# A metaformer of convolution and expert stages on one core: third and fourth convolution rewritten per image, attention products reordered

### What does this kernel compute?

```python
for k in range(4):
    x = x + conv_k(_ln_c(x))     # _ln_c: normalise over the 64 channels, eps 1e-6
    t = tokens(x); t = t + ffn_k(_ln_t(t)); x = images(t)   # top-2 experts of 8, 8, 16, 8
```

```python
def _L2_conv_ref(x, W, bias):              # EPS = 1e-8, p = 256 places
    dots = jnp.einsum('bcp,bcq->bpq', xf, xf)
    norms = jnp.sqrt(jnp.sum(xf * xf, axis=1))
    denom = jnp.maximum(norms[:, :, None] * norms[:, None, :], EPS)
    sim = jnp.square(jax.nn.relu(dots / denom))
    tx = jnp.einsum('oc,bcq->boq', W, xf) + bias[None, :, None]
    out = jnp.einsum('bpq,boq->bop', sim, tx)

def _L3_conv_ref(x, conv_w, conv_b, bn_gamma, bn_beta):
    x_norm = jnp.linalg.norm(x.reshape(b, -1), axis=1)       # one number per image
    cos = einsum(x.reshape(b, hw, c) / x_norm, x.reshape(b, c, hw) / x_norm)
    s = jnp.maximum(cos, 0.0) ** 2
    t = jnp.einsum('oc,bchw->bohw', conv_w, x) + conv_b
    t = batch_norm(t, over=(0, 2, 3)) * bn_gamma + bn_beta   # all 16 images together
    y = jnp.einsum('bnm,bmc->bnc', s, jnp.maximum(t, 0.0).reshape(b, hw, c))
```

### What does the change do?

Third convolution: everything is per image, in slots like those of attention, with no loop. GpSimd normalises (`c2_norm`): beside the inverse root of the variance it takes a second root, of the squared length, and writes each token twice, normalised and with length one. TensorE transposes both copies at once (L1631), computes the dots of either (L1644), the linear part (L1653) without its bias, and the outputs (L1664). The cosine is now the smaller of the unit-length dots and 1e8 times the others (`bounds`, `least`), which does the same as the division by a floored denominator. VectorE adds the bias (`linear`). The diagonal matrix, the product with it and the four scalings by inverse products are gone.

Fourth convolution: one pass. The normalisation of a quarter is a set of steps, `c3_ln`, and for quarters 0 to 2 they stand in the expert stage before, in five new lines of `WHEN`; the fourth comes at the stage's start. The batch mean and variance are computed from the 64 x 65 Gram matrix of the normalised tokens (with a column of ones) in 32 matmuls (L1822) and two products with the convolution's weights (L1828, L1829). The norm of an image comes from the variances (`norms`). Then slots of one image: outputs of image j-5, transposes of j+2, convolution of j-4, dots of j+1. The scaling by the inverse norm goes from the rectifying to the last add (`inv_all`, L1955). The squares have eight buffers, the outputs one bank as before.

Attention: `weigh`, `to_tokens` and `to_channels` and their partners on ScalarE and VectorE get another place or lead.

```diff
@@ WHEN, expert stage 2 @@
-         centre=(None, None, 9, 25), norm=(None, None, 10, 26)),
+         centre=(None, None, 9, 25), norm=(None, None, 10, 26), ln_stats=(24, 40, 56, None), ln_moments=(25, 41, 57, None),
+         ln_scale=(27, 42, 58, None), ln_centre=(28, 43, 59, None), ln_norm=(29, 44, 60, None)),
@@ ffn_dve, extras and end @@
-        for sb, step in due(l, i, "rank", "hits", "combine", "add", "stats", "moments"):
+        for sb, step in due(l, i, "rank", "hits", "combine", "add", "stats", "moments", "ln_stats", "ln_moments"):
...
-            c2_stats(dve, m, s, 0)
-        else:
-            c3_stats(dve, m, s, 0)
+            for i in range(4):
+                c2_stats(dve, m, s, i)
@@ ffn_pool, end @@
     elif l == 1:
-        c2_inverse(pool, m, s, 0)
-    elif l == 2:
-        c3_inverse(pool, m, s, 0)
+        c2_norm(pool, m, s, 0)
+        c2_norm(pool, m, s, 1)
@@ attention: TensorE, ScalarE, VectorE @@
-    c1_slots([(lambda i: by_query(i, 0), 2), (tokens, 3), (max_rows, 1), (weigh, -1),
-              (lambda i: by_key(i, 0), 0), (to_tokens, -1), (project, 3), (lambda i: by_query(i, 1), 2), (to_channels, -1),
+    c1_slots([(lambda i: by_query(i, 0), 2), (tokens, 3), (max_rows, 1),
+              (lambda i: by_key(i, 0), 0), (to_tokens, -2), (project, 3), (to_channels, -2),
+              (lambda i: by_query(i, 1), 2), (weigh, -1),
               (lambda i: by_key(i, 1), 0), (values, 3), (outputs, -2)], also)
...
-    c1_slots([(tokens, 3), (max_rows, 1), (lambda i: exps(i, 0), 0), (queries_keys, 3), (channels, -1), (lambda i: exps(i, 1), 0),
+    c1_slots([(tokens, 3), (max_rows, 1), (lambda i: exps(i, 0), 0), (queries_keys, 3), (channels, -2), (lambda i: exps(i, 1), 0),
...
-    c1_slots([(lambda i: maxima(i, 0), 2), (add, -3), (with_pads, -1), (stats, 4), (normalise, -1),
-              (lambda i: maxima(i, 1), 2), (values, 3), (with_padding, 2)], also)
+    c1_slots([(lambda i: maxima(i, 0), 2), (add, -3), (normalise, -2), (stats, 4),
+              (lambda i: maxima(i, 1), 2), (with_pads, -1), (values, 3), (with_padding, 2)], also)
@@ third convolution: GpSimd's normalisation; slots of TensorE, ScalarE, VectorE, GpSimd @@
+def c2_norm(pool, m, s, i):
...
+    wait_apart(pool, m, s.c2_mv, i + 1)
+    pool.tensor_scalar(m.veps[:, 0:2], m.mv[:, k:k + 2, 1], 1e-6, 1.0, ALU.add, ALU.mult)
+    o.then(pool.tensor_scalar(m.veps[:, 2:4], m.mv[:, k:k + 2, 1], float(C), 1e-30, ALU.mult, ALU.max))
+    pool.tensor_tensor(m.rstd[:, 0:4], m.veps[:, 0:4], m.minus_half[:, 0:4], ALU.pow)
+    o.then(pool.tensor_tensor(m.xc[:, 0:2, :], m.X[:, 2 * i:2 * i + 2, :], bcast(m.mv[:, k:k + 2, 0:1], [P, 2, C]),
+                              ALU.subtract))
...
+    for a in range(2):
+        ins = pool.tensor_tensor(m.an[:, i % 2, :, a, :], m.xc[:, 0:2, :],
+                                 bcast(m.rstd[:, 2 * a:2 * a + 2].unsqueeze(2), [P, 2, C]), ALU.mult)
...
+    c2_slots([(tokens, 2), (dots, 1), (linear, 0), (outputs, -1)], also)
...
+        act.activation(m.relu[:, i % 2, :], m.ps[:, 2 + 2 * (i % 2), :], ACT.Relu, scale=1e8).then_inc(s.c2_relu, 1)
...
+    c2_slots([(bounds, 0), (features, 2), (squares, 0)], also)
...
+        dve.scalar_tensor_tensor(m.least[:, i % 2, :], m.ps[:, 3 + 2 * (i % 2), :], 0.0, m.relu[:, i % 2, :],
+                                 ALU.max, ALU.min).then_inc(s.c2_least, 1)
...
+    c2_slots([(least, 0), (linear, 0), (add, -1), (stats, 5)], also)
...
+    c2_slots([(norm, 3)], also)
@@ fourth convolution: slots of TensorE, ScalarE, VectorE @@
+    def outputs(i):
+        pe.wait_ge(s.c3_sq, i + 1)
+        pe.wait_ge(s.c3_tr, i + 1)
+        if i > 0:
+            pe.wait_ge(s.c3_added, i)
...
+    for sb in range(SUPERS - 1):
+        gram(sb)
+    c3_slots([(outputs, -5), (tokens, 2), (conv, -4), (dots, 1)], also)
...
+    c3_slots([(places, 2), (rectified, -4), (relu, 1)], also)
...
+    c3_slots([(square, 1), (add, -5)], also)
```

More of the change, by code:

```diff
@@ L1149, in ffn_pool @@
     for i in range(U):
-        for sb, step in due(l, i, "scale", "centre", "norm"):
+        for sb, step in due(l, i, "scale", "centre", "norm", "ln_scale", "ln_centre", "ln_norm"):
             if step == "scale":
@@ new lines, in c2_pool, with norm, also, c3_ln @@
+def c2_pool(pool, nc, m, s):
+    def norm(i):
+        if i >= 2:
+            c2_norm(pool, m, s, i)
+    scale, centre, norm_tokens = ffn_pool_norm(pool, m, s, 2)
+    def also(j):
+        if j == 7:
+            scale(0)
+        elif j == 8:
+            centre(0)
+            norm_tokens(0)
+    c2_slots([(norm, 3)], also)
+def c3_ln(m, s, eng, o):
+    def stats(sb):
+        for t in range(ST):
+            ins = eng.bn_stats(m.stats[:, t, :], m.X[:, sb * ST + t, :])
+        o.then(ins)
+    def moments(sb):
+        for t in range(ST):
+            ins = eng.bn_aggr(m.mv3[:, sb * ST + t, :], m.stats[:, t, :])
+        ins.then_inc(s.c3_mv, 1)
+    def scale(sb):
+        eng.wait_ge(s.c3_mv, sb + 1)
+        at = slice(sb * ST, sb * ST + ST)
+        o.then(eng.tensor_scalar(m.veps[:, :], m.mv3[:, at, 1], 1e-6, 1.0, ALU.add, ALU.mult))
+        o.then(eng.tensor_tensor(m.rstd3[:, at], m.veps[:, :], m.minus_half[:, :], ALU.pow))
+    def centre(sb):
+        at = slice(sb * ST, sb * ST + ST)
+        o.then(eng.tensor_tensor(m.xc[:, :, :], m.X[:, at, :], bcast(m.mv3[:, at, 0:1], [P, ST, C]), ALU.subtract))
+    def norm(sb):
+        at = slice(sb * ST, sb * ST + ST)
+        eng.tensor_tensor(m.normal[:, at, 0:C], m.xc[:, :, :], bcast(m.rstd3[:, at].unsqueeze(2), [P, ST, C]), ALU.mult)\
+            .then_inc(s.c3_xn, 1)
+    return stats, moments, scale, centre, norm
@@ L1979, in c3_pool @@
 def c3_pool(pool, nc, m, s):
     o = m.pool_order
-    with o.turns(PAIRS - 1, 1) as p:
-        c3_inverse(pool, m, s, p + 1)
+    _, _, scale, centre, norm = c3_ln(m, s, pool, o)
+    scale(SUPERS - 1)
+    centre(SUPERS - 1)
+    norm(SUPERS - 1)
     pool.wait_ge(s.c3_bmv, 1)
-    o.then(pool.tensor_scalar(m.bveps[:, :], m.bmv[:, 1:2], 1e-5, 1.0, ALU.add, ALU.mult))
     pool.tensor_tensor(m.brstd[:, :], m.bveps[:, :], m.minus_half[:, 0:1], ALU.pow).then_inc(s.c3_brstd, 1)
@@ L2001, in prepare_pe @@
     pe.transpose(m.ps[0:C, 6, 3 * C:4 * C], m.nat[0:C, 4, 0:C], m.ident[0:C, 0:C])
-    for k, (slot, n) in enumerate(((6, 65), (7, 64))):
+    for k, (slot, n) in enumerate(((6, 64), (7, 64))):
         pe.transpose(m.ps[0:n, 6, (5 + k) * C:(6 + k) * C], m.nat[0:C, slot, 0:n], m.ident[0:C, 0:C])
```

664 lines of the change are left out of this document (312 added, 352 removed), and 5 rows, old and new, of the table SEMS.

### What did one profiled run look like?

How to read it: one execution, slowest core, us unless ns; L and a number is a source line. 1 busy time by engine, 2 the same in 40 slices (tenths; PEclk the granted TensorE clock), 3 DMA queues, 4 the chain that set the end, 5 groups by cost and what they waited for, 6 DMA issues and landing times.

```text
span 1096.7 us, 16813 instructions
## 1 busy us (share of the span) xinstructions
PE 888.8 (81%) x5406; PEld 412.6 (38%) x5406; DVE 574.0 (52%) x1939; ACT 443.7 (40%) x800; POOL 379.8 (35%) x453
## 2 busy tenths in 40 slices
PE   4867777896888988887778877889999988668895
PEld 1222222221555656553225655223333324442221
DVE  6787764543444444534656555356464456344542
ACT  3212114653345454443442223234343334656552
POOL 0343433555323222243440020543534422014532
PEclk9787777998589798895895666899999995788977
DMA  9400002222000000001340000322223200002421
GB/s 180 65 18 8 7 9 80 79 91 66 1 2 2 2 2 2 2 2 59 107 147 0 0 0 16 121 73 85 80 81 91 80 1 0 0 1 78 130 78 66
DMA packets 48629, 52.43 MB, mean 48 GB/s; under 512 B 18774, under 2 KB 27114, under 8 KB 48554
## 3 DMA queue, kind: packets, MB, share of 16 engines
q1 hardware_dynamic: 47530, 50.43, 16.9%
q0 software_dynamic: 1024, 1.05, 0.5%
HBM read 49.75 MB, written 1.70 MB: 47 GB/s over the span
## 4 chain that ended last, share of the span: by engine, by line
PE 60%; DVE 17%; issue 9%; POOL 7%; ACT 4%; DMA 1%; SPq 1%; DVEq 1%; POOLq 0%; ACTq 0%
PE ps L772 16%; PE ps L777 10%; PE ps L1260 5%; PE ps L327 4%; PE ps L1305 3%; PE ps L1613 2%; PE ps L1255 2%; DVE code L475 2%; DVE best L471 2%; PE ps L1232 2%; PE ps L1595 2%; POOL work L1140 2%; PE ps L1586 1%; PE ps L714 1%; POOL frstd L1085 1%
## 5 line engine op out<-in xcount | busy, mean ns | idle before, releaser
L772 PE MATMUL ps<-xT,wall 64*128 64x512 f32 x576 | 172.3, 680 | 7.0 <-ACT work L891 3.3
L777 PE MATMUL ps<-work,down 128*64 128x512 f32 x576 | 164.1, 650 | 9.0 <-POOL work L1128 8.3
L1007 DVE TENSOR_TENSOR work<-aq,ps 128x512 f32<-128x512 f32 x128 | 82.2, 684 | 106.9 <-PE ps L772 105.6
L891 ACT ACTIVATE work<-ps,b1t 128x512 f32<-128x512 f32 x160 | 100.4, 685 | 79.7 <-PE ps L772 79.5
L1121 POOL TENSOR_TENSOR work<-xT,cwb 128x512 f32<-128x512 f32 x64 | 81.4, 1274 | 125.2 <-PE ps L772 97.4
L886 ACT ACTIVATE aq<-ps 128x512 f32<-128x512 f32 x128 | 69.4, 594 | 123.8 <-PE ps L772 123.8
L1140 POOL TENSOR_TENSOR work<-work 128x512 f32<-128x512 f32 x56 | 71.1, 1269 | 87.4 <-DVE work L1033 85.1
L772 PEld LDWEIGHTS ps<-xT,wall 64*128 64x128 f32 x576 | 54.0, 204 | 112.0 <-issue 106.2
L1033 DVE SCALAR_TENSOR_TENSOR work<-ps,b1t,cwb 128x512 f32<-128x512 f32 x64 | 47.9, 748 | 82.8 <-PE ps L777 68.5
L772 PE MATMUL ps<-work,wall 64*128 64x512 f32 x256 | 74.2, 656 | 11.8 <-POOL work L1121 6.5
L777 PEld LDWEIGHTS ps<-work,down 128*64 128x64 f32 x576 | 30.0, 140 | 98.0 <-issue 39.0
(11 more groups left out here) (229 smaller groups left out, 1541.8 us busy)
## 6 DMA issues: line engine op xcount, KB each, us to landing
cwb<-weight_rows SPq DMA_DIRECT2D x320, 128.0 KB, 3.0
wall<-in_L_ffn_w_dram SPq DMA_DIRECT2D x4, 512.0 KB, 10.5
wall<-in_L_ffn_W_dram SPq DMA_DIRECT2D x4, 256.0 KB, 9.5
out_dram<-tokens SPq DMA_DIRECT2D x8, 128.0 KB, 1.7
tokens<-in_x_dram SPq DMA_DIRECT2D x1, 896.0 KB, 5.6
ak<-in_L_conv_emb_dram SPq DMA_DIRECT2D x2, 256.0 KB
down<-in_L_ffn_W_dram SPq DMA_DIRECT2D x2, 256.0 KB
down<-in_L_ffn_w_dram SPq DMA_DIRECT2D x1, 512.0 KB
```

The source lines that it names most:

```text
L772: ins = pe.matmul(m.ps[:, bank + half, :], m.wall[r, at + g * P:at + (g + 1) * P], x[r, :], start=True, stop=True)
L777: ins = pe.matmul(m.ps[half * C:half * C + C, bank, :], m.down[l][:, n % G, :], m.hid[:, n % 3, half, :], start=start, stop=True, skip_gro ...
L891: act.activation(m.hid[:, n % 3, half, :], m.ps[:, 2 * (n % 2) + half, :], ACT.Gelu, bias=bias)\
L1007: dve.tensor_tensor(m.hid[:, n % 3, half, :], m.silu[:, n % 2, half, :], m.ps[:, 2 + half, :], ALU.mult)\
```

### How long did it take before?

| | |
|---|---|
| three timed runs | 1092.54, 1095.7, 1098.52 us; median 1095.7 |
| the execution with the profile | 1098.47 us, its span 1096.7 us |
| granted TensorE clock, mean | 0.823 |
| PE / PE weight load | 888.8 us (81%) / 412.6 us (38%) |
| DVE / ACT / POOL | 574.0 (52%) / 443.7 (40%) / 379.8 (35%) |
| the chain that ended last | PE 60%, DVE 17%, issue 9%, POOL 7%, ACT 4% |

### What was predicted before the run?

In the third convolution TensorE's chain of groups was taken to bound, at half clock; in the fourth, two passes and waits. 1098.5 - 30 - 3 + 1 + 2 = 1068.5, less 2.8: 1066 us; range 1052 to 1080, with most of two rivals 1042 to 1088.

### Faster or slower?

The kernel now needs 3.5% less time.

The changed kernel takes 1058.15 us (four runs, 1049.48 to 1060.23) against 1094.12 before (four runs, 1091.95 to 1098.52). That is 36 us less by the medians. The ratio is 0.9646, 95% interval 0.9611 to 0.968, which is some 39 us. The forecast was 1066, its range 1042 to 1088. The execution with the profile took 1056.99, its span 1055.2, with a mean granted clock of 0.843 (before 0.823).

The account below looks back on a forecast made before the run.

Parts of the forecast that it names:

- Third convolution, -30: Third convolution: 60.5 us (upper clock) or 87.5 (lower) against 102.9, so -42 or -15; -30 taken between.
- a bit more than half: Third convolution: the share of the new slots taken to run at the upper clock level, giving -30 us.
- the router's wait: Third convolution: TensorE waits behind the router's normalisation in GpSimd's queue; 6 us in all at upper level, 1 at lower.
- Start of expert 2, -3: Expert stage after the third convolution: GpSimd's first scaling begins at the barrier, not 6 us behind; 0 to -6, middle taken.
- The moved quarters, +1: Expert stage before the fourth convolution: takes in three quarters of its normalisation; +1 us, bounds 0 and +5.
- Fourth convolution, +2: Fourth convolution in one pass: 78 us (upper clock) or 97 (lower) against 90, so -12 or +7; +2 taken.
- The ring: Fourth convolution slot: dots, rectify, square, add, then outputs waiting for that add; TensorE idles 1.9 us a slot.
- Three quarters at the lower level: Fourth convolution: the share taken at the lower clock level, between slots of 4.6 us (upper) and 6.2 (lower).
- Attention, 0: Attention stage: same groups in another order, 1.8 us idle against 1.20 + 0.45; worth 0, bounds -5 and +5.
- The rule weighed: Skill's rule that activity releases TensorE's throttled clock: read plainly, the new denser slots run at the upper level.
- the first two rivals: Third and fourth convolutions wholly at the upper clock level (1040 us, chance 0.16) or the lower (1088, chance 0.22).
- slower by the ring: Fourth convolution: gains are lost if a slot takes 2 us more, 7.8; at 8.5 the time is 1108; chance 0.04.

Follow-up runs that it names:

- experiment 2: The changed kernel with the fourth convolution of before (two passes, no quarter's steps in the expert stage): 1055.08 us, ratio 0.9591.
- experiment 3: The changed kernel with VectorE's add put ahead of its square in each slot of the fourth convolution: 1035.0 us, ratio 0.9496.
- experiment 6: The changed kernel with VectorE's add ahead of its square, and the convolution and its rectifying first in their fourth-convolution slots: 1019.4 us.

### Why was the prediction right, and where it was off?

- **Third convolution, -30, bounds -42 and -15: right.** From first matmul to first matmul the stage is 32.0 us shorter; by the prediction's own measure, from VectorE's last add to the next barrier, it took 73.0 for 102.9, which is -29.9. The slots are the two forecast (2.87 and 5.1 for 3.0 and 5.25). Eight of the fourteen went at the upper level and most of a ninth; in time that is 0.39 of the stage. The mixture, "a bit more than half", was a guess on the clock, and that it held is luck: in four of the six traces with this stage it took 69.6 to 70.5, in the two others 75.5 and 81.8. I had priced the router's wait at 6 us in all at the upper level. It was 2.7 of idle (2.09 and 0.63), and with it seven slots at the lower level from there to the end, 2.3 each. The late barrier was seen too: it came 3.4 us behind VectorE's last add, where before it came 0.3 behind, so 3.1 for the 2.5 put down.
- **Start of expert 2, -3: too small.** It measured 6.5 (210.9 to 213.2 in the twelve traces of kernels with the new third stage, against 219.4 and 218.7). The wait for GpSimd's scaling is gone, as forecast, and it was 3.06 us, so the middle of 0 to -6 was the right size for it. The stage's first 20 us also had 0.88 of the clock and not 0.61; the other 3 or so stand beside that, and it was not in the sum. **The moved quarters, +1:** nothing (experiment 2).
- **Fourth convolution, +2: right**, +1.5 in the traces, and with the right cause. Its parts were off both ways: the first outputs came at 16.3 for 19 (the Gram matmuls took 4.1 us, not 8.6), the ten slots took 55.3 for 58, and the last six 18.2 for some 16. The ring was forecast link by link, and experiment 3 showed it by removing it with one line. "Three quarters at the lower level" was borne out (0.27 at the upper). What I missed stood behind it: a second ring of outputs, transposes, convolution and rectifying, 0.61 us a slot once the first was gone and 1.06 in the last slots already, which experiment 6 took out of the ten slots and cut to 0.55 or less in the last. The Trainium skill ("Perfetto Trace Analysis", Matmuls) asks that independent groups of matmuls rotate through the accumulator banks, so that one's evacuation lies beside the next's matmuls. Both rings come from a single bank (6 for the outputs, 5 for the convolution), and here an order of steps was enough to hide the evacuation in one bank.
- **Attention, 0: not told from 0 by any single pair in the time, wrong in the stage.** A slot at the upper level is 11.6 us as before, its idle 0.22 + 0.45 + 0.95 = 1.62, where 1.65 stood in the earlier trace rows and I had put 1.8:

```profile
374.89 0.25 PE L1268 MATMUL ps<-sight 32*128 32x160 bf16 x4 [0.22 <-issue]
...
377.49 0.25 PE L1268 MATMUL ps<-sight 32*128 32x160 bf16 x4 [0.45 <-ACT pt L1393]
...
380.37 0.25 PE L1268 MATMUL ps<-sight 32*128 32x160 bf16 x4 [0.95 <-issue]
```

  But the stage is 8.4 us shorter in the trace, outside the bounds of 5. The gaps are smaller and stand elsewhere, and the clock stays up longer (0.66 of the time for 0.63); that the one brings the other is argued and not shown. What the sum lacked is this term of the clock, and its other half: expert 1 took 69.2 to 71.6 in four traces with the old order and 71.2 to 80.1 (mean 75.9) in ten with the new one. Why it pays back there isn't settled; it was as short as 71.2 with the new order too. That the two halves nearly cancel in the changed kernel's trace is luck of the sum and no merit of the term.
- **The sum.** 1066 against 1058.15. Between the two traces it is 1068.5 against 1057.0, and the 11.5 are expert 2 with the moved quarters (4.7), the last expert stage (3.8), the first (2.1), the third convolution (2.0) and the fourth (0.5), less 1.6 that attention and expert 1 are over. For the first and the last stage, which the change doesn't touch, I can name no cause but the clock.
- **The rule weighed.** The rule of the Trainium skill ("TensorE: Matmul & The Clock Gate", Part 1) that activity releases the throttle, read plainly, gave 1040. The trace agrees in part, with 1.00 from 595 to 600 and 0.50 from 615 to 620, TensorE busy throughout both. The dense slots did run at the upper level for eight images; behind a wait they ran at the lower one, gapless, for 30 us more. Both happen, so neither of the first two rivals was to be taken alone. The rival "slower by the ring" needed a link of 2 us more that doesn't exist.

### What carries over to other kernels?

Write down, for every slot, which engine's step releases the first one, and follow it round: a loop that closes within the slot is paid in full each time. It may go by swapping two lines on an engine that has time to spare (16 to 23 us of 1058 here). Then look for the next ring, for the first one hides it.

Where the clock has two levels, price a wait by what stands behind it and not by its own length: in the changed kernel 2.7 us of waiting went with 16 us of slower slots. The price is a chance and not a rule, for in another trace 1.9 us went with none. And measure a stage's gain in the whole time too, as stages with unchanged code give some of it back.

### What did the runs show of the hardware?

- TensorE, busy in every microsecond with the same instructions, was granted 1.00 in some stretches and 0.50 in others: 0.50 from 614.6 to 645.3 behind a wait in the changed kernel, and for some 28 us ahead of the wait at the router in experiment 6. Behind waits of 2.1 us the clock fell in four traces of four, behind one of 0.99 in two of six. What moves it from one level to the other isn't settled.
- The same matmul work in another order differed by 8.4 us in its stage: 6.8 of it is busy time at another granted clock (0.83 against 0.81), 1.6 is idle. It did so in every trace (231.2 to 231.8 in eight of ten, 224.6 and 227.3 in the others, against 239.8 to 240.2 in four).
- Dots on both 64-row halves of the tile (L1644) took 2.08 us for eight records of 256 columns at the lower level; on one half (L1595) eight took 3.78.
